# Hidden units of the last feed-forward layer kept as rows in a DRAM table, to be gathered by its experts

## The edit

The dense stage turns each block of hidden units back to rows on TensorE, copies them from PSUM on VectorE and stores them in one table of 1281 columns: 1024 units, 256 old values, the gate weight. It keeps two turns of normalized rows in place of all tiles, two PSUM buffers for the first products in place of four, and does the later node updates between the copies. A new `last_experts` gathers one such row per node, turns the units on TensorE, copies them on ScalarE and does the second products; the first products, the activation and the gather from the second table are gone, and the expert's second weights have two buffers in place of one. `run_experts` loses the options that only the last layer used.

```diff
+def last_experts(nc, a, cst, tiles, experts, gather_at, scatter_at, table, w2, b2, out, s_w2, s_old):
+    RS, YS = 6, 3
+    two = range(2)
+    half = FC1 // 2
+    rows, ys = [a.sb(f"rows{s}", [P, HT]) for s in range(RS)], [a.sb(f"ys{s}", [P, C]) for s in range(YS)]
+    ht, own2, part = [a.sb(f"ht{s}", [P, FC1, P]) for s in two], [a.sb(f"own2{s}", [P, FC1, C]) for s in two], a.sb("part", [P, C])
+    turned, y = [a.ps(f"turned{s}", [P, FC1, P]) for s in two], [a.ps(f"y{s}", [P, 512]) for s in two]
+    s_turned, s_ht, s_y, s_ys, s_go, s_own2, s_part = (a.sem(m) for m in ("turned", "ht", "y", "ys", "go", "own2", "part"))
+    s_rows, s_out = ([a.sem(f"{m}{s}") for s in range(k)] for m, k in (("rows", RS), ("out", YS)))
+    with nc.Block() as block:
+        @block.gpsimd
+        def _(pool):
+            def gather(t):
+                if t >= RS:
+                    pool.wait_ge(s_ys, t - RS + 1)
+                    pool.sem_inc(s_go, 1)
+                nc.gpsimd.indirect_dma_start(
+                    rows[t % RS][:], None, table,
+                    bass.IndirectOffsetOnAxis(ap=gather_at[:, t:t + 1], axis=0)).then_inc(s_rows[t % RS], 16)
+            def scatter(t):
+                pool.wait_ge(s_ys, t + 1)
+                pool.sem_inc(s_go, 1)
+                nc.gpsimd.indirect_dma_start(
+                    out, bass.IndirectOffsetOnAxis(ap=scatter_at[:, t:t + 1], axis=0), ys[t % YS][:], None,
+                    bounds_check=N - 1, oob_is_err=False).then_inc(s_out[t % YS], 16)
+            pool.wait_ge(s_old, 16)
+            for t in range(RS - 1):
+                gather(t)
+            for t in range(tiles):
+                if t:
+                    scatter(t - 1)
+                if t + RS - 1 < tiles:
+                    gather(t + RS - 1)
+            scatter(tiles - 1)
+            for s in range(YS):
+                pool.wait_ge(s_out[s], 16 * ((tiles - s + YS - 1) // YS))
+        @block.vector
+        def _(dve):
+            V = nc.vector
+            def expert(t):
+                return dve.value_load(experts[0:1, t:t + 1], min_val=0, max_val=E1 - 1)
+            def second_weights(t, e):
+                if t >= 2:
+                    dve.wait_ge(s_y, t - 1)
+                V.tensor_copy(own2[t % 2][:], w2[:, bass.ds(e, 1)].rearrange("p a f c -> p (a f) c")).then_inc(s_own2, 1)
+            def emit(t, e):
+                bias2 = b2[:, bass.ds(e, 1), :].rearrange("p a c -> p (a c)")
+                row = rows[t % RS]
+                dve.wait_ge(s_y, t + 1)
+                if t:
+                    dve.wait_ge(s_ys, t)
+                V.tensor_tensor(part[:], y[t % 2][:, 0:C], bias2, ALU.add).then_inc(s_part, 1)
+                dve.wait_ge(s_part, t + 1)
+                dve.wait_ge(s_rows[t % RS], 16 * (t // RS + 1))
+                if t >= YS:
+                    dve.wait_ge(s_out[t % YS], 16 * (t // YS))
+                V.scalar_tensor_tensor(ys[t % YS][:], part[:], row[:, F1 + C:F1 + C + 1], row[:, F1:F1 + C], ALU.mult,
+                                       ALU.add).then_inc(s_ys, 1)
+            dve.wait_ge(s_w2, 16 * (E1 + 1))
+            e = [expert(0), expert(1)]
+            second_weights(0, e[0])
+            second_weights(1, e[1])
+            for t in range(tiles):
+                if t + 2 < tiles:
+                    e.append(expert(t + 2))
+                emit(t, e.pop(0))
+                if t + 2 < tiles:
+                    second_weights(t + 2, e[1])
+        @block.tensor
+        def _(pe):
+            T = nc.tensor
+            def turn(t):
+                pe.wait_ge(s_rows[t % RS], 16 * (t // RS + 1))
+                if t >= 2:
+                    pe.wait_ge(s_ht, 2 * (t - 1))
+                for f in range(FC1):
+                    last = T.transpose(turned[t % 2][:, f, :], rows[t % RS][:, f * P:(f + 1) * P], cst["ident"][:])
+                    if f % half == half - 1:
+                        last.then_inc(s_turned, 1)
+            def products(t):
+                pe.wait_ge(s_own2, t + 1)
+                if t >= 2:
+                    pe.wait_ge(s_ys, t - 1)
+                for f in range(FC1):
+                    if f % half == 0:
+                        pe.wait_ge(s_ht, 2 * t + f // half + 1)
+                    last = T.matmul(y[t % 2][:, 0:C], ht[t % 2][:, f, :], own2[t % 2][:, f, :], start=(f == 0),
+                                    stop=(f == FC1 - 1))
+                last.then_inc(s_y, 1)
+            turn(0)
+            for t in range(tiles):
+                if t + 1 < tiles:
+                    turn(t + 1)
+                products(t)
+        @block.scalar
+        def _(act):
+            S = nc.scalar
+            def copy_rows(t):
+                for k in two:
+                    act.wait_ge(s_turned, 2 * t + k + 1)
+                    if t >= 2 and k == 0:
+                        act.wait_ge(s_y, t - 1)
+                    at = slice(k * half, (k + 1) * half)
+                    S.copy(ht[t % 2][:, at, :], turned[t % 2][:, at, :]).then_inc(s_ht, 1)
+            for t in range(tiles):
+                copy_rows(t)
...
-
-
+            last_experts(nc, Pool_(nc, c2, "exp1"), cst, S1, experts, gather_at, scatter_at, table, w2, b2b, out, s_w2, s_old)
+HT = F1 + C + 1
...
+    w2, b2b, logits, s_w2, table = (front[m] for m in ("w2", "b2b", "logits", "s_w2", "table"))
     two = range(2)
-    HS = 4
+    RS, half = 3, FC1 // 2
+    w1, b1t = a.sb("w1", [P, KC, F1]), a.sb("b1t", [P, FC1])
+    n, hr = [a.sb(f"n{s}", [P, CT, C]) for s in two], [a.sb(f"hr{s}", [P, CT, half * P]) for s in range(RS)]
...
-    p_t = [a.ps(f"p_t{s}", [P, 512]) for s in two]
-    p_h = [a.ps(f"p_h{s}", [P, 512]) for s in range(HS)]
+    p_t, p_h, p_r = ([a.ps(f"{m}{s}", [P, 512]) for s in two] for m in ("p_t", "p_h", "p_r"))
...
-            for c in range(CTURNS):
+            def store_x(c):
                 lo, hi = tiles(c)[0], tiles(c)[-1] + 1
                 sp.wait_ge(s_n, hi)
-                sp.dma_start(ntab[lo * P:hi * P].rearrange("(t p) c -> p t c", p=P), n[:, lo:hi, :]).then_inc(s_store, 16)
-                sp.dma_start(old[lo * P:hi * P, 0:C].rearrange("(t p) c -> p t c", p=P), x[:, lo:hi, :]).then_inc(s_store, 16)
-            sp.wait_ge(s_store, 32 * CTURNS)
+                sp.dma_start(table[lo * P:hi * P, F1:F1 + C].rearrange("(t p) c -> p t c", p=P),
+                             x[:, lo:hi, :]).then_inc(s_store, 16)
+            def store_units(m):
+                lo, hi, at = tiles(m // 2)[0], tiles(m // 2)[-1] + 1, m % 2 * half * P
+                sp.wait_ge(s_hr, (m + 1) * half)
+                sp.dma_start(table[lo * P:hi * P, at:at + half * P].rearrange("(t p) f -> p t f", p=P),
+                             hr[m % RS][:, 0:hi - lo, :]).then_inc(s_kept[m % RS], 16)
+            store_x(0)
+            store_x(1)
+            for c in range(CTURNS):
+                store_units(2 * c)
+                store_units(2 * c + 1)
+                if c + 2 < CTURNS:
+                    store_x(c + 2)
+            sp.wait_ge(s_store, 16 * CTURNS)
+            for k in range(RS):
+                sp.wait_ge(s_kept[k], 16 * ((2 * CTURNS - k + RS - 1) // RS))
...
-            def nodes(c):
-                for i in tiles(c):
-                    to = part[i % 2]
-                    link(V.tensor_tensor(to[:].rearrange("p (h d) -> p h d", d=D), sums[:, i, :, 0:D],
-                                         bc(den[:, i, :], 2, D), ALU.mult))
-                    link(V.tensor_tensor(to[:], to[:], bi[:], ALU.add))
-                    link(V.tensor_tensor(x[:, i, :], x[:, i, :], to[:], ALU.add))
-                    norm.stats(link, V, i, x[:, i, :])
-                norm.variance(link, V, c)
+            def node(i):
+                to = part[i % 2]
+                link(V.tensor_tensor(to[:].rearrange("p (h d) -> p h d", d=D), sums[:, i, :, 0:D],
+                                     bc(den[:, i, :], 2, D), ALU.mult))
+                link(V.tensor_tensor(to[:], to[:], bi[:], ALU.add))
+                link(V.tensor_tensor(x[:, i, :], x[:, i, :], to[:], ALU.add))
+                norm.stats(link, V, i, x[:, i, :])
             def normalized(c):
                 norm.scale(dve, link, V, c)
-                for i in tiles(c):
-                    norm.apply(V, i, n[:, i, :], x[:, i, :]).then_inc(s_n, 1)
+                if c >= 2:
+                    dve.wait_ge(s_t, tiles(c - 2)[-1] + 1)
+                for b, i in enumerate(tiles(c)):
+                    norm.apply(V, i, n[c % 2][:, b, :], x[:, i, :]).then_inc(s_n, 1)
+            def units_back(j):
+                c, m, f = j // FC1, j // half, j % half
+                dve.wait_ge(s_back, j + 1)
+                if f == 0 and m >= RS:
+                    dve.wait_ge(s_kept[m % RS], 16 * (m // RS))
+                V.tensor_copy(hr[m % RS][:, 0:len(tiles(c)), f * P:(f + 1) * P],
```

(113 more changed lines are left out.)

## What the kernel has to compute

```python
def _L1_ffn_ref(x, W1, b1, Wg, bg, Wd, bd):      # x: layer norm of the nodes, 3125 x 256
    H = gelu(x @ W1 + b1, approximate=False)       # 3125 x 1024, one W1 for all experts
    probs = softmax(H @ Wg + bg)                   # 8 experts
    assign = argmax(probs)
    out = 0
    for e in range(8):
        y = H @ Wd[e] + bd[e]                      # 1024 -> 256
        out = out + where(assign == e, probs[:, e] * y, 0)
    return out
x = x + _L1_ffn_ref(_layernorm(x), ...)
```

## Baseline

| what | us |
|---|---|
| median of three runs (2572.66 to 2574.21) | 2573.91 |
| the profiled execution's span | 2572.3 |
| dense stage: first node work on VectorE to the logits | 2118.5 to 2295.0 |
| dense stage: TensorE from the first transpose to the last | 2136.4 to 2294.6 |
| choice of experts and routing, to the first gather | 2295.0 to 2319.1 |
| experts: TensorE from the first transpose to the last product | 2321.9 to 2559.9 |
| last scatter issued | 2561.9 |

### One profiled run, no edit

One profiled execution on the slowest core, in us unless ns is written; L12 is line 12 of the kernel. 1 busy time (PEld: TensorE's weight loads), 2 busy tenths in 40 slices (PEclk: granted clock), 3 DMA queues, 4 the chain that ended last, 5 costly groups with the idle time before them and its releaser, 6 DMA issues. The chain is left out here.

```text
span 2572.3 us, 42722 instructions
## 1 busy us (share of the span) xinstructions
PE 1880.0 (73%) x12059; PEld 1448.7 (56%) x12059; DVE 1645.3 (64%) x3381; ACT 839.0 (33%) x2217; POOL 1190.2 (46%) x1128
## 2 busy tenths in 40 slices
PE   3266666654299974799928787777777767978997
PEld 1245454543277753799925455555555542328997
DVE  8555656553187777665567599999999987022222
ACT  7333333322000011233317344444444433423332
POOL 0277777777400000355500677777777710004442
PEclk9688878877699987899968899999999988988999
DMA  3265555444588824222251455555555515101111
GB/s 81 78 203 188 193 180 182 169 165 163 189 299 291 294 96 153 89 70 73 70 172 39 147 147 146 142 147 145 145 146 142 145 53 211 37 1 50 51 53 30
DMA packets 198892, 345.70 MB, mean 134 GB/s; under 512 B 63569, under 2 KB 114738, under 8 KB 198287
## 3 DMA queue, kind: packets, MB, share of 16 engines
q1 hardware_dynamic: 145306, 196.20, 23.4%
q0 software_dynamic: 53088, 146.77, 18.9%
q10 hardware_dynamic: 274, 0.00, 0.0%
HBM read 222.74 MB, written 121.04 MB: 134 GB/s over the span
## 5 line engine op out<-in xcount | busy, mean ns | idle before, releaser
L1964 POOL DMA_INDIRECT att_rows<-hdram,top_ix x440 | 510.5, 1160 | 263.9 <-issue 133.8
L861 POOL DMA_INDIRECT mtab<-first_w,msgs_ix x280 | 276.6, 988 | 85.4 <-issue 79.9
L1163 POOL IOTA route_column<- 128x50 f32 (+1 forms) x2 | 0.3, 169 | 547.7 <-ACTq L1159 547.7
L1398 PE MATMUL exp_y<-exp_own,exp_ht 128*128 128x256 f32 x1032 | 239.0, 379 | 2.4 <-issue 2.4
L2045 PE MATMUL att_p_acc<-att_msg,att_hot 128*128 128x264 f32 x880 | 224.2, 399 | 20.4 <-DVE att_total L2217 13.3
L729 PE MATMUL msgs_p_m<-nodes_n,msgs_hott 128*128 x592 | 186.9, 470 | 47.6 <-issue 28.9
L2079 ACT ACTIVATE att_enc<-att_p_z 128x1024 f32<-128x1024 f32 x110 | 112.6, 1024 | 297.5 <-PE att_p_z L1985 295.2
L1398 PEld LDWEIGHTS exp_y<-exp_own,exp_ht 128*128 128x128 f32 x1032 | 188.5, 190 | 24.8 <-issue 3.1
L2045 PEld LDWEIGHTS att_p_acc<-att_msg,att_hot 128*128 128x128 f32 x880 | 161.7, 193 | 59.2 <-issue 33.9
L861 POOL DMA_INDIRECT mtab<-msgs_rw,msgs_ix x160 | 159.2, 995 | 69.9 <-issue 45.1
L729 PEld LDWEIGHTS msgs_p_m<-nodes_n,msgs_hott 128*128 128x128 f32 x592 | 133.3, 237 | 75.1 <-issue 54.2
(11 more groups left out here) (403 smaller groups left out, 3998.2 us busy)
## 6 DMA issues: line engine op xcount, KB each, us to landing
first_w<-mtab SPq DMA_DIRECT2D x77, 520.0 KB, 4.6
etab<-msgs_et SPq DMA_DIRECT2D x110, 288.0 KB, 2.5
att_hz<-etab SPq DMA_DIRECT2D x110, 288.0 KB, 2.9
msgs_rw<-mtab SPq DMA_DIRECT2D x45, 520.0 KB
first_w<-in_L_ffn_w SPq DMA_DIRECT2D x16, 512.0 KB, 5.1
ffn0x_w<-in_L_ffn_w SPq DMA_DIRECT2D x16, 512.0 KB
ffn_w<-in_L_ffn_Wd SPq DMA_DIRECT2D x8, 1024.0 KB, 10.6
att_rows<-hdram,top_ix POOLq DMA_INDIRECT x440, 3.2
```

Of the source, the lines that this page charges most:

```text
L861: nc.gpsimd.indirect_dma_start(mtab, bass.IndirectOffsetOnAxis(ap=ix[:, g, q:q + 1], axis=0), rw[g % RS][:, q, :], None).then_inc(s_free[g ...
L1398: last = T.matmul(y[t % 2][:, 0:C], ht[t % 2][:, f, :], own2[:, f, :], start=(f == 0), stop=(f == FC - 1))
L1964: nc.gpsimd.indirect_dma_start(rows[:, g % RS, q, :], None, hdram, bass.IndirectOffsetOnAxis(ap=ix1[:, g, q:q + 1], axis=0)).then_inc(s_ro ...
```

## Timing with the edit

New time over old: 0.9725, so faster.

The changed kernel takes 2501.62 us (median of four runs) against 2573.28 us for the kernel before on the same chip: a ratio of 0.9725, with a 95% interval of 0.9712 to 0.9738.

| stretch | before, us | after, us | difference |
|---|---|---|---|
| span's start to the first work of the dense stage on VectorE | 2115.1 | 2114.2 | -1.0 |
| from there to the first first product | 24.1 | 26.2 | +2.1 |
| first product to the logits | 155.5 | 175.8 | +20.3 |
| logits to the choice of experts | 0.9 | 2.0 | +1.1 |
| choice and routing, to the first gather | 23.5 | 23.5 | 0 |

The account below looks back on a forecast made before the run. The prediction took TensorE to bound both changed stages. From 2574 us it subtracted 84 us for the experts and added 28 us for the dense stage, making 2518; it stated 2517 us, between 2504 and 2535 us.

Parts of the forecast that it names:

- the mechanism and the side: Whole kernel: TensorE bounds both changed stages; faster by over 0.2% with 0.95, within 0.2% with 0.01, slower with 0.04.
- the experts' gain: Experts' stage: 88 us less over 32 tiles, some 4 us given back at its start, 84 us gained.
- about 4.5 us: Expert tile: its time from first product to first product falls from 7.25 us to about 4.5 us.
- a longer start: Start of the experts' stage: a larger first gather, eight transposes and two copies before the first product cost some 4 us.
- The dense stage, forecast at 28 us: Dense stage: transposes, tighter buffers, a later start and the last store together add 28 us.
- The transposes: Dense stage: four more transposes per block, 200 in all at 0.11 us each, add 22 us.
- tighter buffers: Dense stage: an allowance of 2 us for tighter buffers.
- The later start: Dense stage: first products start about 2 us later, after the second turn's root and the first turn's node work.
- The wait for the last store: End of the dense stage: the last store of units must land before the stage ends, 2 us more.
- The forecast that transfers keep up: Expert tile: 787 KB gathered and scattered need an estimated 2.7 us of the 4.5, at about 290 GB/s when busy.
- The prediction's way to a slower kernel: Experts: gathers at twice 53 GB/s hold a tile 7.4 us; no gain there, about 2607 us; slower given 0.04.
- VectorE's time for a tile: Expert tile: VectorE's weight copy, sum and store take near 2.2 us and fit in the shorter tile.

## Afterwards

### Why the time fell, and where the prediction missed

The prediction had the mechanism and the side right, and the gain in its sum was too small: it forecast 2517 us (its own sum gave 2518), between 2504 and 2535, and 2501.6 us was measured. The main cause of the outcome is the first products that each expert tile no longer does on TensorE. A tile's period fell from 7.25 to 4.33 us, over 32 tiles 93 us, and the dense stage gave back 23.5 us. When the kernel before lost seven eighths of the first products and nothing else, it became 60 us faster; with a second buffer for the expert's weights as well, 86 us.

- **The step that failed: the experts' gain, forecast at 84 us, measured at 93.0 us.** It had two parts. The tile was put at "about 4.5 us", above its own parts: 3.5 us of second products and eight transposes of 0.11 us make 4.38. It measured 4.33 on average, so that 32 tiles gained 93.3 us and not 88, 5.3 us more. And 4 us were given back for a longer start. The first gather did bring its rows 1.6 us later (4.5 us from issue to first transpose in place of 2.9). But the start before had been slow too: its first two tiles' first products ran in 9.11 us where later ones need 3.73 us a tile. What the stage takes beyond 32 mean periods, from the first gather to the last product, rose only from 9.0 to 9.3 us, so 0.3 us were lost in place of 4.
- **The dense stage, forecast at 28 us, measured at 23.5 us.** The transposes were sized rightly: 22 us forecast, and with the transposes alone left out the stage's first products took 152.3 us in place of 173.8. The 2 us put down for tighter buffers did not appear; without transposes that stage is no longer than in the kernel before (153.7 us). The later start was right (2.1 us for 2), since ScalarE does the second turn's root before it copies the first turn. The wait for the last store cost 1.1 us, not 2. The transposes (21.5 us), the start and the wait add up to 24.7 us. The first eight first products gave 1.45 us back, 4.78 us in place of 6.23, as the granted clock rose sooner after they began; no term stood for that. It leaves 0.2 us unassigned.
- **The end, not in the sum: 2.6 us.** From the issue of the last scatter to the end of the span it took 7.9 us in place of 10.4. All of it lies in GpSimd's closing instruction (DRAIN), 5.28 us in place of 7.90. It took the longer time in all three kernels whose GpSimd issues 96 transfers in the experts' stage and the shorter one in all three that issue 64, so the dropped gather of old rows is the likely reason; no run changed the number of transfers alone.
- **The forecast that transfers keep up held.** They moved 176 GB/s at a share of 0.59, and transposes waited for rows only at the first two tiles. The prediction's way to a slower kernel, a tile held at 7.4 us by its gathers, did not come about.
- **What the prediction did not name:** the second buffer for the expert's weights. It counted the copy of 1.23 us in VectorE's time for a tile, which says nothing of whether it fits between two uses of the buffer. With one buffer the changed kernel took 2530.7 us, because the tile became copy, second products, copy again: 5.14 us. With two buffers it is 4.33 us. In the kernel before the same copy hid under 3.6 us of first products. The Trainium skill, Perfetto Trace Analysis, section Identifying Performance Opportunities, says that a gap which recurs steadily on the engine that should be full can mean too few buffers for the next tile. The trace agrees: with one buffer TensorE idles 0.55 us in nearly every tile, each time until the weight copy, and with two it does not.

The parts add up for the profiled executions: -93.0 + 23.5 - 2.6, and 1.0 us that the work ahead of the dense stage took less (the change does not touch it), make the -73.0 us to within rounding.

### What to carry to other kernels

When TensorE is full in two stages, work done twice can be done once and its result stored and gathered, as long as the extra transposes (0.108 us for 128 x 128 in f32) cost less than the products saved (3.6 us a tile here) and the transfers fit in the new, shorter tile. Shortening a tile also takes away what hid other work: go through each single-buffered copy and ask whether what is left still covers it. Do not round the period of a loop: 0.17 us too much in each of 32 turns was a third of the miss.

### What the runs showed of the hardware

Three things were not expected.

- A transfer issued by GpSimd takes longer to issue while VectorE copies f32 weights. In the kernel before with an eighth of the first products, the gather of old rows starts 0.44 us into the copy of 1.23 us and takes 1.62 us; the same gather takes 0.95 us where no copy runs. With two weight buffers as well, the gather of normalized rows took 1.59 us in place of 0.98, and one such copy 1.50 us in place of 1.22. The Trainium skill, SBUF — State Buffer, section SBUF: two separate sides, tells of this as the trap in which VectorE blocks transfers that GpSimd issues, through the port pair that the two share. The trace agrees in kind; the loss here is 0.6 to 0.7 us in most tiles, about half of the copy, and no run tested the reason.
- The program ends on GpSimd's closing instruction, and its length goes with the experts' form: 5.28 us in all three profiles with the new experts, where GpSimd issues 64 transfers in the stage, and 7.90 us in all three with the old ones, where it issues 96. That is 82 ns for each transfer in both. It is no price of every transfer: in an earlier stage of the same programs that instruction took 4.96 us after 440 of them. What it does in that time is open.
- The granted clock was 0.50, the lower of its two levels, from 2341 to 2354 us, where the new experts start, after routing had left TensorE mostly idle at 0.50; from 2355 to 2360 us it was 1.00. The first sixteen second products took 5.19 us in place of 3.62. In the kernel before, where the clock was 0.50 from 2319 to 2328 us, the first products of the first two tiles took 9.11 us in place of twice 3.73. So each such start lost about 1.6 us in these products alone, before the change as well as after it.
